# A Mamba block with a low-rank FFN on eight cores: Dt of chunk 0 by matmuls, new instruction orders, weight casts placed around a turn, low-rank matmuls on all 128 rows

## The edit

- Dt of chunk 0: 16 matmuls with a broadcast column of W_x give Dt on all 128 partitions, and ScalarE copies it to dtrep. delta and v of tile 0 move ahead, Z of tile 0 behind slot 0. The later chunks keep the way through HBM.
- PE_FIRST, ACT_FIRST, PE_MAIN and ACT_MAIN are laid anew.
- Weight casts: the 23 groups other than W2 start at slot 10 (before, all 31 ran from slot 24 to 174), one each 5 slots; the 8 of W2 run from slot 158 to 193. Chunk 1 starts at slot 128.
- Low-rank terms: the operands of L745 and L781 stand on 128 partitions (zeros beyond the 16 used, or four copies that are partial sums). The 32 matmuls of L756 write four groups of 32 output partitions in turn instead of 16 partitions.
- ltT takes the place of bt, and so waits for dp of the next chunk. Four more memsets; one of them, and a wait for it, stands ahead of GpSimd's first weight and x loads.

```diff
-    for s, it in ((-14, ("PR2", 0)), (-12, ("PR3", 0)), (-6, ("Z", 0)), (-3, ("VT", 0))):
+    for s, it in ((-15, ("DR", 0)), (-14, ("PR2", 0)), (-12, ("PR3", 0)), (-9, ("VT", 0)), (1, ("Z", 0))):
         pe[s].append(it)
-        act[s + 1].append(it)
+        act[s + (3 if it[0] == "Z" else 1)].append(it)
+    act[-14] += [("DEL", 0), ("LN", 0)]
     act[-13] += [("BNC", 0)]
-    act[-10] += [("DTREP", 0)]
-    act[-7] += [("DEL", 0), ("LN", 0)]
...
-        pool[(g - 1) * NP + 3].insert(0, ("V", g))
+        pool[(g - 1) * NP + 3 if g else -9].insert(0, ("V", g))
...
     for k, tile in enumerate(groups):
-        pool[3 * NP + 5 * k].append(("CAST", tile, 2 if tile == T_DD else 4))
+        at = 10 + 5 * k if tile not in range(T_W2, T_CD) else CS + 30 + 5 * (tile - T_W2) // 4
+        pool[at].append(("CAST", tile, 2 if tile == T_DD else 4))
...
+        def dt_rows(it):
+
+            ps = bank(it)
+            t.wait_ge(*emptied(("X2", 0, NDT - 1)))
+            for k in range(NDT):
+                at = K_WX + k * 33 + 2 * NST
+                i = t.matmul(ps[:], cst[:, at:at + 1].broadcast_to([P, P]), xc_tile(k),
+                             start=(k == 0), stop=(k == NDT - 1))
+            i.then_inc(full(it), 1)
...
+        def dt_copy(it):
+            ps = bank(it)
+            s_.copy(dtrep[:], ps[:]).then_inc(free(it), 1)
...
             for kt in (range(28), range(28, 32))[k]:
-                i = t.matmul(ps[0:16, 0:TH], lt2[:, kt * 16:(kt + 1) * 16], hh[:, kt * TH:(kt + 1) * TH],
-                             start=(kt == 0), stop=(kt == 31))
+                r = 32 * (kt % 4)
+                i = t.matmul(ps[r:r + 32, 0:TH], lt2[:, kt * 32:(kt + 1) * 32], hh[:, kt * TH:(kt + 1) * TH],
+                             start=(kt < 4), stop=(kt >= 28))
...
-                                     ltrow[0:16, (m % 8) * P:(m % 8 + 1) * P],
-                                     su[0:16, (m // 8) * TH:(m // 8 + 1) * TH],
+                                     ltrow[:, (m % 8) * P:(m % 8 + 1) * P],
+                                     su[:, (m // 8) * TH:(m // 8 + 1) * TH],
...
-                    t.matmul(ps[:, e * TH:(e + 1) * TH], e2z[0:17, q * P:(q + 1) * P], su2[0:17, :],
+                    t.matmul(ps[:, e * TH:(e + 1) * TH], e2z[:, q * P:(q + 1) * P], su2[:],
                              start=False, stop=False)
...
-        p.dma_start(out=e2z[16:17, :], in_=b2_in).then_inc(s_b2, 16)
+        p.memset(e2z[:], 0.0).then_inc(s_setup, 1)
+        p.wait_ge(s_setup, 1)
+        p.dma_start(out=e2z[112:113, :], in_=b2_in).then_inc(s_b2, 16)
```

One line of PE_MAIN and one of ACT_MAIN, before and after, as a sample of the new orders ("|" ends a slot):

```diff
-Z.4 F.0.2 | | F.0.3 F.0.4 | | F.0.5 X1.6 V.5 | F.0.6 | | F.0.7 | | X1.7 | F.0.8 F.0.9 | | Z.5 |
+Z.4 F.0.2 | | F.0.3 | F.0.4 | F.0.5 F.0.6 | V.5 X1.6 | | F.0.7 | X1.7 | F.0.8 | F.0.9 | Z.5 | F.0.10 F.0.11 |
...
-F.0.2 F.0.3 F.0.4 F.0.5 | V.5 X1.6 | E.6 | L.6 | | | F.0.6 F.0.7 X1.7 | Q.1.1 | F.0.8 F.0.9 |
+F.0.4 F.0.5 | E.6 | V.5 X1.6 | F.0.6 F.0.7 | L.6 X1.7 | Q.1.1 | | F.0.8 Z.5 F.0.9 F.0.10 F.0.11 | V.6 |
```

More of the change, by code:

```diff
@@ L30 @@
 EPS = 1e-5
-N_SETUP = 5
+N_SETUP = 9
 T_X, T_Z, T_WO, T_W1, T_W2, T_CD, T_DD, N_TILES = 0, 16, 32, 48, 80, 112, 120, 122
@@ L63 @@
 PE_FIRST = """
[L64 to L68, removed]
@@ L69 @@
-PC Z.14 Z.15 | V.15 | | | | | | | | V.16 | | | | | | Z.16 | |
+| X1.0 | | X1.1 | | V.1 Z.1 | | X2.0 | X2.1 | | X1.2 | | V.2 | Z.2 | | | Z.3 | | X1.3 | | X2.2 V.3 | X1.4 |
+X2.3 | | X1.5 | | | X2.4 | X1.6 V.4 | | | | Z.4 | | Z.5 | | X2.5 V.5 | X1.7 | | X2.6 | | | Z.6 | | V.6 |
+X1.8 | X2.7 | | Z.7 | | | | X1.9 V.7 | X2.8 | X2.9 | | X1.10 | | X1.11 | | Z.8 | | V.8 | | X2.10 | | Z.9 | |
+X1.12 | V.9 | X2.11 | | X1.13 | | X2.12 | | V.10 | X1.14 | | X2.13 | | | Z.10 | | V.11 X2.14 | Z.11 | | |
+X1.15 | | | | Z.12 | V.12 | | | | | | | | Z.13 V.13 | X2.15 | | | | PB | | V.14 PC | Z.14 | | | | | Z.15 | |
@@ L70 @@
+| Z.16 V.15 | | | | | | | V.16 |
 """
 ACT_FIRST = """
[L72 to L76, removed]
@@ L77 @@
-E.12 | L.12 | | | X1.14 | V.12 | | | X1.15 E.13 | L.13 | | | | V.13 X2.14 Z.12 X2.15 Z.13 | | | E.14 | L.14 |
-| | | V.14 | | | E.15 | L.15 | PB B | | PC Z.14 Z.15 | V.15 N | | | E.16 | L.16 | | | | V.16 | | | | | |
-Z.16 |
+| | | E.1 L.1 | | X1.0 X1.1 | V.1 | E.2 | | L.2 | X2.0 | Z.1 X1.2 | V.2 | X2.1 | E.3 | Z.2 L.3 | Z.3 | |
+X1.3 | | | | | X2.2 E.4 X1.4 V.3 X2.3 | | | | L.4 X2.4 | V.4 | | | | | | Z.4 E.5 | X1.5 |
+L.5 E.6 X1.6 Z.5 V.5 | | | | X2.5 X2.6 L.6 | | | X1.7 V.6 | E.7 X2.7 | | | X1.8 | Z.6 L.7 | | | Z.7 X1.9 | |
@@ L80 @@
+| E.8 | V.7 | X2.8 | L.8 | | X1.10 | Z.8 | X2.9 V.8 | | | | X1.11 E.9 | L.9 | | | X2.10 | V.9 | |
+X1.12 E.10 | | X2.11 L.10 | | Z.9 | V.10 | X1.13 | E.11 L.11 | | X1.14 X2.12 X2.13 | | | V.11 Z.10 E.12 | |
+Z.11 | | X2.14 | | L.12 | V.12 X1.15 | E.13 | | | L.13 | | Z.12 | | | | E.14 Z.13 V.13 | | | | X2.15 | |
+L.14 | PB | | | E.15 B | V.14 PC | | | Z.14 L.15 | | V.15 | N | | | | E.16 L.16 Z.15 | Z.16 | V.16 |
 """
 PE_MAIN = """
-X1.0 | X2.0 X1.1 | | P X2.1 | V.1 Z.1 | O.0.0.0 | O.0.0.1 O.0.1.0 | | O.0.1.1 O.0.2.0 | | X1.2 O.0.2.1 |
@@ L83 @@
-O.0.3.0 | X2.2 O.0.3.1 | O.1.0.0 | X1.3 | V.2 O.1.0.1 | S.0.1 | O.1.1.0 | Z.2 | Z.3 | X2.3 O.1.1.1 V.3 |
-O.1.2.0 | X1.4 | O.1.2.1 | O.1.3.0 | O.1.3.1 | LA U.0 | X1.5 | V.4 F.0.0 | LB F.0.1 | S.1.1 X2.4 | X2.5 |
-Z.4 F.0.2 | | F.0.3 F.0.4 | | F.0.5 X1.6 V.5 | F.0.6 | | F.0.7 | | X1.7 | F.0.8 F.0.9 | | Z.5 |
-F.0.10 F.0.11 | V.6 X2.6 | Z.6 X2.7 | F.0.12 | F.0.13 | X1.8 | F.0.14 | T.0.0 | F.0.15 | V.7 | X1.9 T.0.1 |
-D.0.0.0 D.0.0.1 | | D.0.0.2 | D.0.0.3 X2.8 | Z.7 X1.10 | V.8 | Z.8 X2.9 | | D.0.1.0 | D.0.1.1 D.0.1.2 |
@@ L88 @@
[L88 to L92, removed]
@@ L93 @@
-D.1.2.1 D.1.2.2 | D.1.2.3 | | D.1.3.0 D.1.3.1 V.16 | D.1.3.2 | D.1.3.3 | | | | Z.16 |
+X1.0 | X2.0 | X1.1 P | V.1 | Z.1 X2.1 | O.0.0.0 | O.0.0.1 O.0.1.0 | | O.0.1.1 O.0.2.0 | | X1.2 O.0.2.1 |
+O.0.3.0 | O.0.3.1 | X2.2 O.1.0.0 | X1.3 | V.2 O.1.0.1 | S.0.1 | O.1.1.0 | Z.2 | Z.3 | X2.3 O.1.1.1 |
+V.3 O.1.2.0 | X1.4 | O.1.2.1 | O.1.3.0 | O.1.3.1 | LA U.0 X1.5 | | V.4 F.0.0 | LB F.0.1 | S.1.1 X2.4 | X2.5 |
+Z.4 F.0.2 | | F.0.3 | F.0.4 | F.0.5 F.0.6 | V.5 X1.6 | | F.0.7 | X1.7 | F.0.8 | F.0.9 | Z.5 | F.0.10 F.0.11 |
@@ new lines @@
+| V.6 | X2.6 Z.6 | X2.7 F.0.12 | F.0.13 | X1.8 | F.0.14 | T.0.0 | F.0.15 | | V.7 X1.9 T.0.1 |
+D.0.0.0 D.0.0.1 | | D.0.0.2 | D.0.0.3 X2.8 | | Z.7 X1.10 | Z.8 X2.9 V.8 | | D.0.1.0 | D.0.1.1 D.0.1.2 |
+D.0.1.3 | | X1.11 D.0.2.0 | D.0.2.1 V.9 | D.0.2.2 | D.0.2.3 | Z.9 | D.0.3.0 | X2.10 | X2.11 D.0.3.1 |
+D.0.3.2 Z.10 | V.10 | U.1 D.0.3.3 | | F.1.0 X1.12 | | F.1.1 X1.13 | | S.0.2 F.1.2 | V.11 F.1.3 | |
+Z.11 X2.12 X2.13 | F.1.4 | F.1.5 | F.1.6 | F.1.7 | V.12 X1.14 | F.1.8 | | F.1.9 | X1.15 | F.1.10 |
@@ L94 @@
+F.1.11 F.1.12 | | Z.12 F.1.13 | | X2.14 V.13 | Z.13 | X2.15 T.1.0 | | F.1.14 F.1.15 | |
+D.1.0.0 T.1.1 D.1.0.1 V.14 | D.1.0.2 | D.1.0.3 | | D.1.1.0 | D.1.1.1 | D.1.1.2 | PB | V.15 | Z.14 Z.15 |
+D.1.1.3 | | D.1.2.0 | D.1.2.1 D.1.2.2 | D.1.2.3 PC | | D.1.3.0 | D.1.3.1 V.16 D.1.3.2 | D.1.3.3 | | Z.16 | |
+ |
 """
 ACT_MAIN = """
-X1.0 | E.1 | L.1 X2.0 X1.1 | V.1 P | | X2.1 Z.1 | | | | | O.0.0 | O.0.1 X1.2 O.0.2 E.2 | L.2 QP | O.0.3 | | |
-YP X1.3 V.2 E.3 | L.3 | O.1.0 X2.2 | S.0.1 | Z.2 Z.3 X2.3 | | Q.0.1 V.3 O.1.1 | X1.4 | | O.1.2 |
@@ L98 @@
-O.1.3 LA E.4 | L.4 U.0 | | X1.5 V.4 E.5 | L.5 LB | F.0.0 F.0.1 S.1.1 | X2.4 X2.5 Z.4 | | | |
-F.0.2 F.0.3 F.0.4 F.0.5 | V.5 X1.6 | E.6 | L.6 | | | F.0.6 F.0.7 X1.7 | Q.1.1 | F.0.8 F.0.9 |
-Z.5 F.0.10 F.0.11 V.6 Z.6 X2.6 X2.7 | | F.0.12 F.0.13 | X1.8 | | | E.7 | L.7 F.0.14 V.7 F.0.15 | | | | | | |
-T.0 E.8 | L.8 X1.9 X2.8 Z.7 X1.10 D.0.0 E.9 | L.9 V.8 X2.9 | | | | D.0.1 | | X1.11 | Z.8 V.9 | D.0.2 | | |
-E.10 | L.10 | | X2.10 Z.9 | X2.11 Z.10 | | V.10 | | D.0.3 | U.1 E.11 | L.11 X1.12 X1.13 | F.1.0 F.1.1 |
@@ L103 @@
[L103 to L106, removed]
+E.1 | X1.0 L.1 | | P X1.1 | X2.0 V.1 | X2.1 Z.1 | | | | E.2 | QP O.0.0 | X1.2 L.2 O.0.1 O.0.2 | | | O.0.3 | |
+YP X1.3 E.3 V.2 | | X2.2 S.0.1 L.3 | | O.1.0 Z.2 Z.3 X2.3 O.1.1 | Q.0.1 | | | V.3 O.1.2 X1.4 |
@@ new lines @@
+E.4 L.4 O.1.3 LA | | U.0 | V.4 X1.5 | E.5 L.5 LB | F.0.0 F.0.1 | S.1.1 | X2.4 X2.5 Z.4 | | | F.0.2 F.0.3 |
+F.0.4 F.0.5 | E.6 | V.5 X1.6 | F.0.6 F.0.7 | L.6 X1.7 | Q.1.1 | | F.0.8 Z.5 F.0.9 F.0.10 F.0.11 | V.6 |
+X2.6 Z.6 X2.7 | | | | F.0.12 F.0.13 | | X1.8 | E.7 L.7 | F.0.14 F.0.15 V.7 | | | | | T.0 X1.9 |
+D.0.0 E.8 L.8 | | | X1.10 X2.8 Z.7 V.8 | | X2.9 E.9 | | D.0.1 X1.11 L.9 | | | | V.9 | | E.10 Z.8 | |
+Z.9 X2.10 | X2.11 D.0.2 L.10 Z.10 | | | V.10 D.0.3 U.1 | | X1.12 | | E.11 L.11 | F.1.0 X1.13 F.1.1 | S.0.2 |
@@ L107 @@
+V.11 E.12 Q.0.2 | F.1.2 F.1.3 Z.11 X2.12 X2.13 | L.12 | F.1.4 F.1.5 | | F.1.6 F.1.7 V.12 | | X1.14 E.13 | | |
+F.1.8 F.1.9 Y.0 X1.15 | | F.1.10 F.1.11 L.13 | | | | F.1.12 F.1.13 X2.14 Z.12 V.13 X2.15 Z.13 | | | |
+E.14 F.1.14 F.1.15 L.14 | | T.1 | V.14 | | | | E.15 | | D.1.0 | L.15 | PB V.15 B | N | | | Z.14 | Z.15 E.16 |
+| L.16 PC D.1.1 | | | D.1.2 | | V.16 D.1.3 | Z.16 |
 """
@@ L461, in build_nc @@
     rstd = nc.alloc_sbuf_tensor("rstd", [P, TH], F32)
```

(78 more changed lines are left out.)

## The computation

```python
# x: 16 x 2048 x 1024; d_inner 2048, d_state 16, FFN 4096
xc, z = split(x @ W_in.T)
xc = silu(causal_depthwise_conv4(xc))
xp = xc @ W_x.T                          # 33 columns: B, C, Dt
delta = softplus(xp[..., -1:] * w_dt + b_dt)
h_t = exp(delta * A) * h_{t-1} + delta * xc * B_t      # 16 states per channel
y = (sum_n h_t[n] * C_t[n] + D * xc) * silu(z)
x = layernorm(x + y @ W_out.T)
# FFN; even, odd: alternate ones of tokens 1..16 of each sequence
m1 = (even[:4] outer odd[:4]).reshape(H, D);  m2 = (even[4:] outer odd[4:]).reshape(D, H)
h = gelu(x @ W1.T + scale * x @ m1.T + b1)
out = h @ W2.T + scale * h @ m2.T + b2
x = layernorm(x + out)
```

## The kernel as it stood

| | us |
|---|---|
| median of 3 runs | 3560.98 (3556.77 to 3582.67) |
| profiled execution | 3555.79 |
| its span, slowest core | 3553.9 (cores 3535.1 to 3553.9) |
| VectorE busy | 3082.7 (87%) |
| TensorE busy | 3081.2 (87%) |
| ScalarE busy | 2716.4 (76%) |
| GpSimd busy | 939.3 (26%) |

### One profiled run, no edit

One profiled execution on the slowest core, in us unless ns is written; L12 is line 12 of the kernel. 1 busy time (PEld: TensorE's weight loads), 2 busy tenths in 40 slices (PEclk: granted clock), 3 DMA queues, 4 the chain that ended last, 5 costly groups with the idle time before them and its releaser, 6 DMA issues.

```text
span 3553.9 us, 72108 instructions; the slowest of 8 cores (3535.1 to 3553.9 us)
## 1 busy us (share of the span) xinstructions
PE 3081.2 (87%) x21346; PEld 2057.7 (58%) x21688; DVE 3082.7 (87%) x2688; ACT 2716.4 (76%) x4186; POOL 939.3 (26%) x1330
## 2 busy tenths in 40 slices
PE   6666658999899998999999998999999998888897
PEld 2333335666666666666666665666666665556676
DVE  0999978999899998999999998999999999999600
ACT  4666657888788978889788977889778887879432
POOL 6322123121431223111431224212341214202132
PEclk9888779999999999999999999999999999999999
DMA  7456688745644465445644465444644455344576
GB/s 118 68 81 91 91 161 171 173 140 152 190 128 140 147 179 148 129 143 150 191 142 140 143 176 157 123 141 143 180 150 127 140 150 161 116 122 128 173 227 190
DMA packets 300965, 517.04 MB, mean 145 GB/s; under 512 B 45784, under 2 KB 97368, under 8 KB 299104
## 3 DMA queue, kind: packets, MB, share of 16 engines
q1 hardware_dynamic: 268688, 421.34, 40.5%
q0 software_dynamic: 13840, 72.05, 12.7%
q10 hardware_dynamic: 18064, 19.02, 1.7%
HBM read 550.63 MB, written 57.29 MB: 171 GB/s over the span
## 4 chain that ended last, share of the span: by engine, by line
PE 42%; DVE 18%; ACT 17%; issue 15%; DMA 4%; POOL 2%; another core or an unknown queue 1%; ACTq 1%; DVEq 1%; POOLq 0%; SPq 0%
DVE hq L1071 12%; PE ps_f L618 8%; ACT da L919 7%; PE ps_f L769 7%; PE ps_dbx L586 6%; PE ps_f L733 6%; DVE hm L1081 5%; PE ps_y L606 5%; PE ps_f L675 3%; DMA wr<-w_scr 2%; PE ps_f L634 2%; ACT L919 2%; ACT hh L980 1%; ACT L980 1%; PE ps_f L756 1%
## 5 line engine op out<-in xcount | busy, mean ns | idle before, releaser
L1071 DVE TENSOR_TENSOR_SCAN hq<-da,state,ps_dbx 128x512 bf16<-128x512 f16 x1536 | 1851.5, 1259 | 122.4 <-PE ps_dbx L586 100.2
L919 ACT ACTIVATE da<-delta,prm_sb 128x512 f16<-128x512 f32 x2048 | 1334.5, 712 | 117.5 <-DVE hq L1071 108.3
L586 PE MATMUL ps_dbx<-dp,vt 128*128 128x256 bf16 x4096 | 638.2, 280 | 242.1 <-DVE hq L1071 229.0
L1071 DVE TENSOR_TENSOR_SCAN hq<-da,ps_dbx 128x512 bf16<-128x512 f16 x512 | 586.6, 1201 | 139.3 <-PE ps_dbx L586 124.8
L586 PEld LDWEIGHTS ps_dbx<-dp,vt 128*128 128x128 bf16 x4096 | 372.6, 99 | 490.8 <-issue 393.8
L1081 DVE TENSOR_TENSOR hm<-hq,crep 128x2048 bf16<-128x2048 bf16 x512 | 650.9, 1271 | 0.2 <-DVE hq L1071 0.2
L606 PE MATMUL ps_y<-hm,cst_sb 128*128 128x512 bf16 x1900 | 528.0, 396 | 15.6 <-DVE hm L1081 3.3
L618 PE MATMUL ps_f<-xT,wr 128*128 128x512 bf16 x2008 | 502.9, 394 | 32.7 <-DMA wr<-wts 16.8
L733 PE MATMUL ps_f<-y,wr 128*128 128x256 bf16 x4096 | 487.2, 274 | 20.6 <-ACT zs L860 5.9
L1212 POOL CAST state<-hq 128x4 f32<-128x4 bf16 x384 | 72.3, 188 | 1618.8 <-DVE hm L1081 1618.6
L769 PE MATMUL ps_f<-hh,wr 128*128 128x256 bf16 x4096 | 479.4, 273 | 4.8 <-ACT hh L980 3.9
(11 more groups left out here) (93 smaller groups left out, 2542.3 us busy)
## 6 DMA issues: line engine op xcount, KB each, us to landing
wr<-w_scr SPq DMA_DIRECT2D x1488, 256.0 KB, 3.1
w_scr<-wts POOLq DMA_DIRECT2D x30, 1024.0 KB, 12.8
crep<-c_scr POOLq DMA_DIRECT2D x32, 512.0 KB, 5.5
outT<-rr ACTq DMA_DIRECT2D x16, 1024.0 KB, 5.7
wr<-wts POOLq DMA_DIRECT2D x48, 256.0 KB, 5.7
wr<-w_scr SPq DMA_DIRECT2D x96, 128.0 KB, 2.4
xt_scr<-xt POOLq DMA_DIRECT2D x8, 1024.0 KB, 10.6
wr<-xt_scr SPq DMA_DIRECT2D x64, 128.0 KB, 3.5
```

The source lines that it names most:

```text
L586: i = t.matmul(ps_dbx[s % 2][:, tb * 256:(tb + 1) * 256], vt[g % 2][:, tb * P:(tb + 1) * P], dp[:, k * 1024 + tb * 256:k * 1024 + (tb + 1) ...
L919: s_.activation(da[:, (e % NDA) * T:(e % NDA + 1) * T], delta[g % 2][:], AF.Exp, scale=a_col(dt, 2 * k + n)).then_inc(s_da, 1)
L1071: v.tensor_tensor_scan(hq[:, at:at + T], da[:, (e % NDA) * T:(e % NDA + 1) * T], ps_dbx[s % 2][:, n:2 * T:2], first, OP.mult, OP.add).then ...
```

## On the chip

| | before | after |
|---|---|---|
| undisturbed executions, us | 3556.77 to 3582.67 | 3449.14, 3457.13 |
| profiled execution, us | 3555.79 | 3449.14 |
| span of its slowest core | 3553.9 | 3447.6 |
| VectorE busy | 3082.7 | 3096.4 |
| TensorE busy | 3081.2 | 3001.0 |

Two of the four executions (their median, 3526.28 us, counts them) had the cores of one die at a lower clock, and such executions are left out of the ratio and of all that follows. So the change is worth 3.2%, some 110 us, where 38 us were forecast.

The account below looks back on a forecast made before the run. VectorE's scans set the pace with TensorE close behind. Start 10, casts 12, low-rank 5 in the tail and 17 elsewhere, less 6 for the orders, sum to 38 us: 3561 to about 3523 us, range 3486 to 3560 us.

Parts of the forecast that it names:

- the orders as a loss of 6 us: All passes: new orders leave slot content nearly alone but split GELU and SiLU groups, one or two more table loads a pass.
- The averages that the forecast stood on: Steady 1200 us: VectorE busy 1139.80 us and TensorE 1108.74 us, so TensorE work removed comes back only in part.
- The strongest way to the other side: Scan slots: new order makes ScalarE late with da or bank copies, 4 us a pass, 3580 us; slower by over 1% 0.06.
- The start: Before the first scan: Dt by 16 more matmuls replaces two DMAs; first scan near 75 us, about 10 us won.
- The low-rank stage: Matmuls of L756: four column groups can overlap, 3.6 us to perhaps 1.2; 5 us won in the tail, 17 us elsewhere.
- took half, 17 us: Outside the tail: 34 us of TensorE work saved by overlapped column groups, half of it counted as time won.
- The casts: Turn from chunk 0 to 1: eight of ten casts now fall on chunk 0's up projection; 12 us won.
- the two waits that the forecast named at the turn: Chunk 0 to 1, with casts running: the Dt row's second DMA took 16.52 us, an output weight load 20.82 us.
- The idle time that it put on this turn: From 500 to 700 us VectorE was idle for 37.5 us, about 29 more than its steady rate.

## Looking back

### Why the prediction was wrong

The forecast was 3523 us, from a start 10 us shorter, 12 us from the casts, 22 us from overlapped low-rank matmuls (5 in the tail, 17 elsewhere), and 6 us lost to the new orders. The kernel took 3449 and 3457 us against 3557 to 3583 before.

**The main cause: the new instruction orders.** With them alone the kernel before took 0.9828 of its time (0.9764 to 0.9891), 61 us less; with the old orders put back into the finished kernel, its profiled span was 67.6 us longer, and it was only 36 us faster than the kernel before. Two things in the orders, each tried alone, make most of that:

- In the pass of chunk 0 the old order put two convolutions and two projections into one slot, five times. Between one slot's products and the next TensorE was away from 135.78 to 142.42 us, and VectorE, with two buffers of products, stood 4.62 us; it stood 0.74 to 3.64 us at the other four. The new orders of this pass alone gave 27 us (ratio 0.9925, 0.9897 to 0.9953) and took VectorE's idle time from 140 to 440 us from 20.3 to 1.5 us.
- In six passes ScalarE reached its store of the output before GpSimd had multiplied it by 1/sigma. It stood 4.7 us in its own queue, then TensorE 3.65 us for a bank, then VectorE 5.08 us. Making 1/sigma two slots earlier, one token and with it GpSimd's two multiplications, gave 38 us (0.9893, 0.9856 to 0.9930) on the slowest core and 33.7 us in the mean over the cores.

27 + 38 us match the 61 us of the orders within the intervals, but the two were not run together, and something is left beside them: from 1300 to 2500 us the moved token gave VectorE 19.9 us more busy time and all the new orders 34.5. Which of the other moves give the rest stays open; a part of it went into VectorE's own multiplication by C, which took 1307 ns with the new orders and 1271 with the old.

**The step that failed: the orders as a loss of 6 us.** The forecast weighed them by content and table loads and found nearly the same slots with a few more loads. The loads did rise (on the SiLU of z from 64 to 84, on GELU from 108 to 115, on the logarithm of delta from 6 to 37), and ScalarE's busy time rose by 97.9 us, but that time was hardly on the path: ScalarE had been busy 76% of the span, and VectorE's idle time for its decays before scans from a kept state fell from 16.0 to 7.2 us. A load cost 1283 ns in every group, and the next activation followed within 0.01 us (load 1335.65 + 1.28, decay at 1336.94). The Trainium skill, "ScalarE: Activation LUTs", section "What ACT_TABLE_LOAD costs", gives the same 1283 ns and adds a drain of about 1380 ns; this trace has no such gap behind the load. What counted was how long one engine's queue kept another waiting at one place, and the rows for it were in the trace of before: VectorE idle for 20.3 us with no other engine near its limit from 140 to 440 us, and ScalarE's wait for GpSimd's product with 1/sigma, 23.3 us in 5 times. The averages that the forecast stood on, 1139.80 us of VectorE and 1108.74 us of TensorE in 1200 us, said that TensorE was nearly full. They did not say that stalls of 3 to 6 us stood at fixed places, where no saving of TensorE's work was needed to remove them.

**Also left out: that a gain in the orders was possible at all.** The strongest way to the other side was given as an order that makes ScalarE late, at 3580 us; the same reasoning with the sign turned, an old order that makes ScalarE late, was not asked. So the range ended at 3486 us.

**The start was right.** Dt by matmuls put the first scan at 75.88 us, forecast near 75; 9.3 us won, forecast about 10.

**The low-rank stage was right in the stage and in the tail, and too large elsewhere.** The 32 matmuls of 128x256 in the tail fell from 3.66 to 1.24 us, forecast 1.2. The Trainium skill, "TensorE: Matmul & The Clock Gate", section "Why this matters for your kernels", advises to put the outputs of small-M matmuls at PSUM partitions 32j:32j+32, so that each lands in a column group of its own, and gives a speedup for it; the trace agrees, 28 of them in 0.95 us being 34 ns each against 114 ns before. Undoing the low-rank part in the finished kernel lengthened the span of the slowest core by 22.2 us, forecast 22, but that agreement is luck of which core is slowest: the mean over the eight cores rose by 15.0 us, 6.9 of them in the tail. TensorE was spared 41 us of this stage in the whole kernel (60.9 to 19.9 us), and outside the tail some 8 us of them came back, where the forecast took half, 17 us. That step was mis-sized too.

**The casts: the size was right, the mechanism in one of its two parts.** Forecast 12 us; with the old places of the casts the finished kernel gave 17 us net by VectorE's busy time on the slowest core, and 12.1 us by the spans of cores 0 to 3. By the ratios (0.9762 with the old places, 0.9681 without) it would be 29 us, but their intervals overlap. Of the two waits that the forecast named at the turn, the long landing of an output weight (20.82 us) is gone, as the chain of waits has no such transfer from 380 to 564 us; the landing of the Dt row did not get shorter (16.5 us before, 22.6 after). The idle time that it put on this turn, 29 us over the steady rate, is 27 us (37.5 less 10.0).

By means over the cores of the profiled executions, the orders alone give 69.9 us (61.1 by the run with the old orders put back), low-rank 15.0, casts 12.1 and start 9.4 us, 98 to 106 us in all; the whole change is 103.9 us. This is a sum of single removals, not a proof that the parts do not act on each other.

### What to carry to other kernels

When the bounding engine is fed through two buffers, list its waits over 2 us and where in the pass they recur, before counting anyone's total work: here a stall of 5 us in each of six passes was worth some 34 us, and one token removed it. A queue that computes should issue a DMA only where its data have long been ready, for its wait stands in front of all that follows. Batching work to save table loads is no gain by itself where that engine is not the limit: here 98 us more of ScalarE went with 110 us less of time.

### What the runs showed that was not expected

- The slowest core is a coarse measure for a part of the change. Undoing the low-rank part cost the slowest core 22.2 us and the eight cores 15.0 us in the mean; the moved token gave 38 us by the first and 33.7 us by the second, 5.6 us a pass for a wait of 5.08 us.
- VectorE's multiplication by C, the same instruction on the same shapes, took 1271 ns before, 1285 with the token moved, 1307 with all the new orders. No run here shows why.
- TensorE's granted clock from 140 to 440 us was 0.82 before and 0.88 with only chunk 0's orders new, between the levels of 1.2 and 2.4 GHz that it changes between; TensorE was busy 190.41 and 195.51 us there. The matmuls of L586 took 0.60 us for four at the higher level and 1.01 us at the lower. Part of the 27 us may come with the clock: of the five bunches of before, the four that began at the lower level made VectorE wait 3.42 to 4.62 us, the one at the higher level 0.74 us. The part of the clock in the 27 us was not separated.
- With casts running, a streamed weight load took 33.45 us from issue to landing, against a median of 3.1 us over the whole kernel before. TensorE itself stood 8.51 us for it.
